# Selecting the relation ahead of the matmul in the third edge pass of a graph network kernel

### Which function is being tuned?

```python
h = jnp.maximum(_layernorm(x, axis=-1), 0.0)
x = x + _L1_gnn_ref(h, edge_index, edge_type_8, ...)
...
h = jnp.einsum('ni,rio->rno', x, W)
counts = segment_sum(ones, edge_type * N + dst, num_segments=8 * N).reshape(8, N)
msgs = h[edge_type, src] / jnp.maximum(counts, 1.0)[edge_type, dst][:, None]
agg = jax.ops.segment_sum(msgs, dst, num_segments=N)
out = agg + x @ root + bias
# batch norm over the nodes and mish follow
```

### What was edited?

The weight and the relation are taken apart. `edge_tables` writes a table of 0/1 rows in bf16 (`rel_mask`, eight rows of 128 a tile) to DRAM, and keeps the weight of each edge as one column (`own_weight`). In the third pass the table's rows of a tile are read into all 128 partitions (`RM`). VectorE multiplies the transposed source rows, which stay in PSUM (`hS`), by the eight 0/1 rows (`HM`). TensorE multiplies each of the eight parts by its relation's matrix and adds the products in one PSUM bank, and ScalarE applies the weight (`MSG`). The steps behind it move one iteration back. The two transposes of a tile go to two banks, `hS` and `hD`, and ScalarE copies out only the second.

```diff
@@ edge_tables
+            for r in range(R):
+                last = dve.tensor_scalar(rel_rows[:, :, r, :], turned[:, 1, :, :], float(r), None, ALU.is_equal)
+            last.then_inc(rel_made, 1)
...
-            link(dve.tensor_copy(mine[:, :], a_ps[:, T:2 * T]))
-            for r in range(R):
-                link(dve.tensor_scalar(nxt[:, 0, :], typ[:, :], float(r), None, ALU.is_equal))
-                link(dve.tensor_tensor(k.rel_weight[:, :, r], nxt[:, 0, :], mine[:, :], ALU.mult))
+            link(dve.tensor_copy(k.own_weight[:, :], a_ps[:, T:2 * T]))
...
+            for half in range(2):
+                sp.dma_start(k.rel_mask[half * H:(half + 1) * H, :], rel_rows[:, half, :, :].rearrange("h r p -> h (r p)"))\
+                    .then_inc(rel_out, 16)
@@ edges_third, sync
+                    w.freed(sp, "hm", n)
+                    sp.dma_start(RM[b][:, :], k.rel_mask[t:t + 1, :].to_broadcast([C, R * P])).then_inc(w.moves["m_in"][b], 16)
@@ edges_third, vector
                 now, first = s.at(6, i, b0), s.at(2, i, b0)
                 if now:
                     t, b, n = now
                     p.masks(dve, [krow, krow], t, b, n)
-                    w.done(dve, "rel", n)
-                    w.freed(dve, "ps", n, 2)
-                    for h in range(2):
-                        last = dve.tensor_tensor(
-                            PM[b % 2][:, h * 4:h * 4 + 4, :], rel[h][:, :].rearrange("p (r c) -> p r c", c=C),
-                            k.rel_weight[:, t, h * 4:h * 4 + 4].rearrange("p (r c) -> p r c", c=1).to_broadcast([P, 4, C]), ALU.mult)
-                    last.then_inc(w["pm"], 1)
+                    w.done(dve, "hT", n)
+                    w.landed(dve, "m_in", b, n)
+                    w.freed(dve, "rel", n, 2)
+                    dve.tensor_tensor(HM[b % 2][:, :, :], hS[:, 0:P].rearrange("c (r p) -> c r p", r=1).to_broadcast([C, R, P]),
+                                      RM[b][:, :].rearrange("c (r p) -> c r p", p=P), ALU.mult).then_inc(w["hm"], 1)
...
-                    dve.tensor_tensor(PS[b % 2][:, :, :], PM[b % 2][:, 0:4, :], PM[b % 2][:, 4:8, :], ALU.add)\
...
-                    dve.tensor_tensor(PQ[b % 2][:, :, :], PS[b % 2][:, 0:2, :], PS[b % 2][:, 2:4, :], ALU.add)\
...
-                    dve.tensor_tensor(MSG[b][:, :], PQ[b % 2][:, 0, :], PQ[b % 2][:, 1, :], ALU.add)\
@@ edges_third, tensor
-                if at := s.at(8, i, b0):
+                if at := s.at(9, i, b0):
...
                     p.sums(pe, [tot, tot], [MSG[b][:, :]], b, n)
...
+                if at := s.at(7, i, b0):
+                    t, b, n = at
+                    w.done(pe, "hm", n)
+                    w.freed(pe, "msg", n, 1)
+                    for r in range(R):
+                        last = pe.matmul(rel[:, 0:C], HM[b % 2][:, r, :], k.w_rel[:, r, :], start=r == 0, stop=r == R - 1)
+                    last.then_inc(w["rel"], 1)
                 if at := s.at(6, i, b0):
                     t, b, n = at
                     p.spread_keys(pe, [krow, krow], t, b, n, 1)
-                    w.done(pe, "ht", n)
-                    w.freed(pe, "pm", n, 1)
-                    for h in range(2):
-                        last = pe.matmul(rel[h][:, :], HT[b][:, 0, :],
-                                         k.w_rel[:, h * 4:h * 4 + 4, :].rearrange("c r d -> c (r d)"), start=True, stop=True)
-                    last.then_inc(w["rel"], 1)
                 if at := s.at(5, i, b0):
                     t, b, n = at
                     w.done(pe, "h", n)
                     w.freed(pe, "ht", n, 1)
-                    for half in range(2):
-                        last = pe.transpose(hT[:, half * P:(half + 1) * P], H[b][:, half, :], k.ident[:, :])
+                    w.freed(pe, "hm", n, 1)
+                    for half, to in enumerate((hS, hD)):
+                        last = pe.transpose(to[:, 0:P], H[b][:, half, :], k.ident[:, :])
                     last.then_inc(w["hT"], 1)
@@ edges_third, scalar
+                if at := s.at(7, i, b0):
+                    t, b, n = at
+                    w.done(act, "rel", n)
+                    w.freed(act, "tot", n)
+                    act.mul(MSG[b][:, :], rel[:, 0:C], k.own_weight[:, t:t + 1]).then_inc(w["msg"], 1)
...
-                    act.copy(HT[b][:, :, :].rearrange("c s p -> c (s p)"), hT[:, 0:2 * P]).then_inc(w["ht"], 1)
+                    act.copy(HT[b][:, :], hD[:, 0:P]).then_inc(w["ht"], 1)
```

More of the change, by code:

```diff
@@ L412, in edge_tables @@
         turned = sb("turned", [H, 2, 2, P])
+        rel_rows = sb("rel_rows", [H, 2, R, P], BF16)
         flat = sb("flat", [P, 2, T])
@@ L434, in edge_tables @@
         exponent = sem("exponent")
+        rel_made, rel_out = sem("rel_made"), sem("rel_out")
         block = ctx.enter_context(nc.Block())
@@ L460, in _ @@
             dve.tensor_copy(turned[:, :, :, :].rearrange("p a b c -> p (a b c)"), a_ps[0:H, :]).then_inc(rows_ready, 1)
+            dve.wait_ge(rows_ready, 1)
+            for r in range(R):
+                last = dve.tensor_scalar(rel_rows[:, :, r, :], turned[:, 1, :, :], float(r), None, ALU.is_equal)
+            last.then_inc(rel_made, 1)
             dve.wait_ge(nxt_done, 1)
@@ L615, in _ @@
             sp.dma_start(flat[:, :, :], flat_rows).then_inc(flat_in, 16)
+            sp.wait_ge(rel_made, 1)
+            for half in range(2):
+                sp.dma_start(k.rel_mask[half * H:(half + 1) * H, :], rel_rows[:, half, :, :].rearrange("h r p -> h (r p)"))\
+                    .then_inc(rel_out, 16)
             sp.wait_ge(w_ready, 2)
@@ L622, in _ @@
             sp.wait_ge(w_in, 32)
+            sp.wait_ge(rel_out, 32)
 def split_rows(nc, k):
@@ L1437, in edges_third @@
                                            for b in range(count)]
-        p = EdgePass(nc, ctx, "e3", k, 0, Norm.STEPS + "nm h hT ht rel pm ps pq msg y o osq st", "x_in x1_in",
+        p = EdgePass(nc, ctx, "e3", k, 0, Norm.STEPS + "nm h hT ht hm rel msg y o osq st", "x_in x1_in m_in",
                      "g_in o_out", L)
@@ L1442, in edges_third @@
         XS, XD, H = sb("XS", [P, 2 * C]), sb("XD", [P, C]), sb("H", [P, 2, C])
-        HT = sb("HT", [C, 2, P])
-        PM, PS, PQ = sb("PM", [P, R, C], 2), sb("PS", [P, R // 2, C], 2), sb("PQ", [P, R // 4, C], 2)
+        HT = sb("HT", [C, P])
+        HM = sb("HM", [C, R, P], 2)
+        RM = [ctx.enter_context(nc.sbuf_tensor(f"e3_RM{b}", [C, R * P], BF16)) for b in range(L)]
         MSG, OX, OSQ = sb("MSG", [P, C]), sb("OX", [P, 2 * C]), sb("OSQ", [P, C])
@@ L1447, in edges_third @@
         bank = lambda name: ctx.enter_context(nc.psum_tensor(f"e3_{name}", [P, 512], F32))
-        krow, tot, hT, stat = (bank(n) for n in ("krow", "tot", "hT", "stat"))
+        krow, tot, stat, rel = (bank(n) for n in ("krow", "tot", "stat", "rel"))
         y = [bank(f"y{b}") for b in range(2)]
-        rel = [bank(f"rel{h}") for h in range(2)]
+        hS, hD = bank("hS"), bank("hD")
         stats_taken = ctx.semaphore("e3_stats_taken")
@@ L1473, in step @@
             def step(i, b0):
-                if at := s.at(9, i, b0):
+                if at := s.at(10, i, b0):
                     t, b, n = at
@@ L1482, in step @@
                     p.gather_linked(pool, XS[b][:, :], k.OX, t, b, "g_in")
-            s.each(pool, step, 9)
+            s.each(pool, step, 10)
             w.drain(pool, "o_out", T)
@@ L1516, in step @@
                     ln.stats(dve, (XS[b][:, C:2 * C], XD[b][:, :]), b, n)
[L1517 to L1520, removed]
-                    dve.tensor_tensor(PS[b % 2][:, :, :], PM[b % 2][:, 0:4, :], PM[b % 2][:, 4:8, :], ALU.add)\
-                        .then_inc(w["ps"], 1)
                 if first:
@@ L1525, in step @@
                     ln.mean(dve, b, n)
[L1526 to L1529, removed]
-                    dve.tensor_tensor(PQ[b % 2][:, :, :], PS[b % 2][:, 0:2, :], PS[b % 2][:, 2:4, :], ALU.add)\
-                        .then_inc(w["pq"], 1)
                 if first:
@@ L1540, in step @@
                         .then_inc(w["nm"], 1)
[L1541 to L1544, removed]
-                    dve.tensor_tensor(MSG[b][:, :], PQ[b % 2][:, 0, :], PQ[b % 2][:, 1, :], ALU.add)\
-                        .then_inc(w["msg"], 1)
                 if first:
@@ L1549, in step @@
                     ln.inverse(dve, b, n)
-            s.each(dve, step, 9)
+            s.each(dve, step, 10)
             dve.wait_ge(w["st"], T + L)
@@ L1561, in step @@
             def step(i, b0):
-                if at := s.at(11, i, b0):
+                if at := s.at(12, i, b0):
                     t, b, n = at
@@ L1573, in step @@
                     w.freed(pe, "o", n, 2)
-                    pe.matmul(y[b % 2][:, 0:C], HT[b][:, 1, :], k.root[:, :], start=True, stop=True, skip_group_check=True)\
+                    pe.matmul(y[b % 2][:, 0:C], HT[b][:, :], k.root[:, :], start=True, stop=True, skip_group_check=True)\
```

(16 more changed lines are left out.)

### Where does the old version spend its time?

How to read it: one execution, slowest core, us unless ns; L and a number is a source line. 1 busy time by engine, 2 the same in 40 slices (tenths; PEclk the granted TensorE clock), 3 DMA queues, 4 the chain that set the end, 5 groups by cost and what they waited for, 6 DMA issues and landing times. The chain is left out here.

```text
span 6085.6 us, 105588 instructions
## 1 busy us (share of the span) xinstructions
PE 4481.8 (74%) x22422; PEld 3198.6 (53%) x22422; DVE 4250.0 (70%) x18480; ACT 2478.5 (41%) x6573; POOL 4002.6 (66%) x4813
## 2 busy tenths in 40 slices
PE   7776665499989998998999957777777777666610
PEld 2232222377766666665666645555566666555510
DVE  8877776666655554778999967777555555599920
ACT  0122221377754443333444458888322222244410
POOL 0577777566665554555666637676788888777767
PEclk9999998699975555999999978888888888755555
DMA  0000000366642222663333335555222222122222
GB/s 7 2 1 1 1 1 7 103 220 217 221 129 80 81 80 80 193 193 99 93 94 94 94 113 173 173 173 173 89 67 66 67 66 66 54 77 77 77 80 81
DMA packets 727032, 572.40 MB, mean 94 GB/s; under 512 B 99616, under 2 KB 630804, under 8 KB 726501
## 3 DMA queue, kind: packets, MB, share of 16 engines
q1 hardware_dynamic: 626148, 387.56, 21.0%
q0 software_dynamic: 100352, 179.07, 10.7%
HBM read 284.76 MB, written 295.91 MB: 95 GB/s over the span
## 5 line engine op out<-in xcount | busy, mean ns | idle before, releaser
L1122 ACT COPY e_totsb<-e_tot 128x128 f32<-128x128 f32 x980 | 255.9, 261 | 645.0 <-PE e_tot L1116 630.5
L364 ACT COPY so_base<-so_run 128x392 f32<-128x392 f32 x392 | 190.2, 485 | 803.8 <-PE so_run L322 634.4
L1099 PE MATMUL e_krow<-ident,key 128*128 128x128 f32 x1960 | 493.1, 344 | 28.7 <-DVE e_totsb L1078 28.7
L1116 PE MATMUL e_tot<-e_totsb,e_carry 128*128 128x128 f32 x1960 | 497.8, 347 | 0.0
L318 PE MATMUL so_pick<-so_base,so_lo_t 128*128 128x392 f32 x784 | 381.2, 571 | 133.2 <-DVE so_got L265 129.1
L1082 POOL DMA_INDIRECT e_XX<-out,index x392 | 385.0, 982 | 129.4 <-issue 78.5
L392 POOL DMA_INDIRECT pairs_dram<-so_numbers,so_place x392 | 385.9, 984 | 109.1 <-POOL so_place L388 109.1
L1582 PE MATMUL e_rel<-w_rel,e_HT 128*128 128x512 f32 x784 | 385.1, 614 | 65.0 <-DVE e_PM L1508 65.0
L1099 PEld LDWEIGHTS e_krow<-ident,key 128*128 128x128 f32 x1960 | 410.0, 259 | 29.6 <-DVE e_totsb L1078 29.6
L1116 PEld LDWEIGHTS e_tot<-e_totsb,e_carry 128*128 128x128 f32 x1960 | 412.9, 261 | 0.0
L1107 DVE TENSOR_SCALAR e_carry<-e_krow,key,last 128x128 f32<-128x128 f32 x980 | 394.9, 403 | 0.0
(11 more groups left out here) (421 smaller groups left out, 15030.6 us busy)
## 6 DMA issues: line engine op xcount, KB each, us to landing
ox_dram<-e_XO SPq DMA_DIRECT2D x196, 128.0 KB
n_X<-in_x SPq DMA_DIRECT2D x97, 256.0 KB
h_dram<-n_H SPq DMA_DIRECT2D x97, 256.0 KB
ox_dram<-n_X SPq DMA_DIRECT2D x97, 256.0 KB, 2.6
g_dram<-n_G SPq DMA_DIRECT2D x97, 256.0 KB, 2.7
ox_dram<-n_O SPq DMA_DIRECT2D x97, 256.0 KB, 3.1
n_O<-ox_dram SPq DMA_DIRECT2D x97, 256.0 KB
n_X<-ox_dram SPq DMA_DIRECT2D x97, 256.0 KB
```

The lines of the kernel that those rows point to most:

```text
L1099: pe.matmul(banks[b % 2][:, 0:P], self.k.key[:, self.o, t + 1:t + 2].to_broadcast([P, P]), self.k.ident[:, :], start=True, stop=True).then ...
L1116: pe.matmul(banks[b % 2][:, 0:C], self.carry[b][:, :], self.totsb[(b - 1) % self.L][:, :], start=False, stop=True).then_inc(self.w["tot"], 1)
L1122: act.copy(self.totsb[b][:, :], banks[b % 2][:, 0:C]).then_inc(self.w["totsb"], 1)
```

### What were the times without the change?

| | |
|---|---|
| median of three runs | 6086.34 us (6085.5 to 6087.3) |
| profiled execution, its own time | 6087.41 us |
| span of its profile | 6085.6 us |
| `rel` matmuls, first start to last start | 2771.1 to 3522.5 us |
| TensorE busy, whole span | 4481.8 us (74%) |
| VectorE busy, whole span | 4250.0 us (70%) |
| ScalarE busy, whole span | 2478.5 us (41%) |
| GpSimd busy, whole span | 4002.6 us (66%) |

### What did the forecast say?

The prediction took a loop through TensorE and VectorE to bound the third pass, adding 353 us over 196 tiles. With some weight on another 123 us for the clock it forecast 6450 us, range 6370 to 6630.

### What happened to the run time?

Run time went up by 10.3%.

The changed kernel takes 6707.16 us, the median of four runs (6701.35 to 6737.94), against 6086.59 us for the kernel before, or 620.6 us more. By the means of the runs the ratio is 1.103, with a 95% interval of 1.0996 to 1.1064. The profiled execution has a span of 6699.6 us, 614.0 us more than that of the kernel before.

The account below looks back on a forecast made before the run.

Parts of the forecast that it names:

- VectorE was the limit and is relieved: Third edge pass: VectorE, busy 349.31 of 350 us, is the bound; losing three adds relieves it by work alone.
- The ring's length at the full clock: Third pass: one loop through TensorE and VectorE takes 5.63 us a tile, 1.80 above before, 353 us over 196 tiles.
- The clock: TensorE in the third pass: pauses bring a 0.85 clock, 3.57 us become 4.20, another 123 us, given some weight.
- What stayed off the path: Third pass: ScalarE's messages, the 256 KB table read a tile and the table's making stay off the loop.
- The way to the other side: Third pass: if the loop does not bind, TensorE limits, 3.50 us a tile, near 6022 us; chance of faster 0.07.

### Why the direction was right and the time 257 us too low

**The main cause.** The change puts VectorE's new product behind the masks of its tile; the masks wait for keys that TensorE issues behind the eight products of the tile before, and the next transposes wait for the product, since they overwrite the bank it reads. TensorE and VectorE therefore take turns, and each tile costs both engines' parts. With the product merely moved ahead of the masks, the same work took 6039.35 us instead of 6707.16, 0.8% below the kernel before. Exchanging two operations on one engine takes back all of the loss. Of the 620.6 us about 326 are the ring of waits at the full clock, and about 292 the lower clock that TensorE's pauses bring.

**VectorE was the limit and is relieved: right, and it bought nothing by itself.** VectorE's busy share of the pass fell from all of it to 45% (89.38 of 200 us), while a tile went from 3.83 to 6.98 us on average.

**The ring's length at the full clock: right.** The forecast was 3.57 us on TensorE, 1.86 on VectorE and 0.2 for the handoffs, 5.63 us, or 353 us over 196 tiles. With TensorE's pause filled with useless matmuls the clock stayed at 1.00, the ring was 3.54 + 1.81 + 0.17 = 5.52 us, and the kernel stood 326.0 us above the kernel before (6414.91 against 6088.9, measured together). In the changed kernel itself, 24 of the 185 tiles that start between 2800 and 4100 us ran at a clock of 1.00 and took the same 5.52 us.

**The clock: the step that failed.** The prediction took 0.85, the mean clock of another stage with pauses, worked out 123 us from it, and let only about 11 of them into its 6450 (6086 and 353 are 6439). The measured price is 292 us (6707.16 with the pauses, 6414.91 with them filled). The changed kernel's own tiles agree: 6.98 us on average against 5.52 at a clock of 1.00 makes 286 us over 196 tiles. The mechanism was named, the term mis-sized, in two ways. First, a mean clock over a stretch counts the pauses, in which the clock reads 1.00 in the tile looked at and nothing runs. From 2800 to 3000 us the changed kernel's mean clock is 0.79. With two levels, 1.00 and 0.50 (2.4 and 1.2 GHz), that is an estimated 84 of the 200 us at the lower one; as the pauses read 1.00, these lie in the 142.44 us that TensorE works, and are more than half of them. In one tile with the low clock TensorE's part was 5.17 us, 1.45 times the forecast 3.57, where 0.85 makes 1.18 times. Second, it was booked as a chance and not as the likeliest case, though the same sum had just put a pause of about 2 us into every tile.

The Trainium skill, "TensorE: Matmul & The Clock Gate", section "A second HAM failure mode: psum-queue depth-cycling", describes another kernel, in bf16, whose TensorE idles briefly between groups of matmuls, often enough that its clock swings between the low and the full level, and which pays for it in throughput. The trace here agrees for f32, though not for every turn: with a pause of about 2 us in each, the clock swung between 0.50 and 1.00, and 24 of 185 tiles escaped the low level.

**What stayed off the path: right.** For the messages on ScalarE and the 256 KB of table rows a tile no engine waits long. In the kernel with the product moved, TensorE is busy 294.58 of 300 us at a clock of 1.00 with both in place, and the moved data (172 GB/s there) still don't hold it. The table's making costs nothing that shows: the pass begins 2.3 us earlier than before.

**The way to the other side: a real one, but not that of this order.** The prediction put 6022 us on a kernel whose ring does not bind, and gave it a small chance. With the product ahead of the masks the kernel reached 6039.35, with TensorE as the limit at 3.58 us a tile where 3.50 was counted. The change as it stands is slower because of its order, not because of its idea.

**Open.** Two banks for the transposed source rows, with the order left as it is, were not tried; the pass already holds eight PSUM banks. Why the moved product leaves 0.45 us between keys and transposes is open too, and so is what lets some of the changed kernel's tiles escape the low clock.

### What carries over to other kernels?

When a change moves a step to another place of a pipeline, write down for the engines it touches who waits for whom within one iteration, with buffers of depth one counted as waits: a ring through two engines costs the sum of their parts, however far each is relieved. Price the clock with it: where the ring makes TensorE pause in each turn, cost its work at both levels of the clock and take the two as bounds, not at the mean clock of a stretch, for the pauses flatter that mean. Here the bounds are 5.52 us a tile at the full clock and an estimated 9.06 at the lower one (twice 3.54 of work, and 1.98 of pause), and the tiles took 6.98 on average. And before such an idea is dropped, look for the one operation that can be issued earlier in its engine's order; here that was worth 668 us.

### What did the runs show of the hardware?

- The fall of the clock can come after the pause and not in it, and its place moves from turn to turn. In the changed kernel's tile that starts at 3101.02 us the clock reads 1.00 for the first 0.4 us of work, 0.50 behind that, and 1.00 again before the keys. In the tile that starts at 3108.17 it reads 0.50 by 3108.45; in the one that starts at 3120.84 it is still 1.00 up to 3121.90; and in the one between, from 3115.32 on, it does not fall at all.
- Useless work can pay: about 2.1 us of added matmuls a tile, put into TensorE's pauses, made the changed kernel 292 us faster than it was without them, and with them the clock stayed at 1.00 where it had read 0.79.
- At the full clock, with the product moved ahead of the masks, eight f32 matmuls of 128 columns, each with its own weights, took 1.79 us from the first to the keys (3103.17 to 3104.96), 0.22 us each. In the kernel before, the two 512-column matmuls that they replace took as long: 2 x 4 x 128 columns, 1.79 us from 3102.94 to the next transposes at 3104.73.
- One VectorE product of 1024 elements a partition, PSUM read by broadcast and a bf16 table, took 1.21 us; the two of 512 elements in the kernel before took 1.28 together.
